# Odd and even tiles of an attention stage: row maxima, deviations, routing and two kinds of transposes in another order

## The chip, the cores and the metric

The program runs on one core of one Trainium2 chip. The metric is the time of one execution in device microseconds (us). Engines are named as in the profile: PE is TensorE (PEld its loads of weights), DVE is VectorE, ACT is ScalarE, POOL is GpSimd, SP issues DMAs. PE's clock has two levels, 2.4 GHz (1.00 in the profile's granted clock) and 1.2 GHz (0.50).

## The reference, cut to what matters

A block of a transformer over 2048 tokens of width 256: a modulated layer norm, attention of 16 heads within a sliding window, a second modulated layer norm, and a mixture of 16 experts (4 for each token) with a shared expert. What the change touches is this part:

```
scores = einsum(q, k) * SCALE ; scores = where(mask, scores, -inf)   # per chunk of 64 queries
attn   = softmax(scores) ; out = einsum(attn, v)
x  = x + ga * (out @ w_out.T)
h  = layernorm(x) * (1 + cb) + sb                                     # "h2" in the kernel
scores = abs((h @ ru_w.T) * silu(h @ rg_w.T)) ; probs = softmax(scores)
idx = top_k(probs + extra_bias, 4)                                    # experts of each token
y   = sum over the 4 experts of w * expert(h)  +  shared expert(h)
```

## The kernel before

The program has three stages, each written by hand engine by engine, with semaphores between the engines: `project_qkv` (0 to about 80 us), `attention_and_routing` (to about 312 us) and `experts_and_output`. The change lies in the second, whose loop runs over 16 tiles of 128 tokens, n = 0 to 15. Two neighbouring tiles make a pair, e = n // 2; the layer norm and the routing work on pairs, a part of them in the even and a part in the odd tile. On every engine the instructions are taken in the order in which they are written: an engine that waits holds up all that is written behind.

What one tile asks of the engines, by the names of the code:

- **Scores for the row maxima**: `scores(n, t, q)` on PE, four groups q of four heads, into the banks SB0 and SB1 by turns (a mask matmul, L1355, and four matmuls, L1358). DVE's `row_max` (L1109) reduces each group. Groups 0 and 1 of tile n + 2 are made at the end of tile n, groups 2 and 3 of tile n + 1 early in tile n. `scores(.., 2)` waits for the `row_max` of group 0, since it overwrites SB0, and `scores(.., 3)` for that of group 1.
- **Scores again, transposed**: `scores_t(n, t, q)` on PE (L1368, L1370) into TB0 and TB1, then ACT's `exps` (L967), then `weigh(n, q)` on PE (L1380), which multiplies with the values into the bank O.
- **The maxima, transposed**: `transpose_max` (L1386) into the bank Y, which first has to be read by `o_lo` (it waits for `oT_lo`); ACT's `max_out` and a DMA bring them to the next tile's mask.
- **The output of the tile before**, m = n - 1: DVE's `normalise` (L1118, L1122) reads O, PE's `transpose_o` (L1391) puts it into Y, ACT's `o_hi` and DVE's `o_lo` (L1127) split it into a high and a low part, `project_out` (L105) multiplies with the output's weights, and DVE's `residual` (L1137) and `moments` (L1147, L1148) add the input and take mean and variance.
- **Once for each pair**: DVE's `deviations` (twelve small operations on two numbers per partition, L112 to L119: an inverse square root), ACT's `normalise_x1` (L938), POOL's `modulate` (L803, L809), which makes the rows of h2; PE's `transpose_h2` (L1404, into the bank X), ACT's `h2_hi` (L943), DVE's `h2_lo` (L1161), PE's `router` (X), then `router_exp` parts 0 and 1 on ACT (L950, L953) and on DVE `route_scores` (L1173 to L1180), `route_probs` (L1187 to L1191), `route_choice` (L1199 to L1211: the best four experts). PE's `ranks` (L1418, L1419) counts rows per expert into X, DVE's `take_ranks` (L1220) reads that, `place` (L1227 to L1234) makes addresses, POOL's `weights` (L819 to L827) the routing weights, and POOL's `dispatch` sends the rows by indirect DMAs (L148).

In the kernel before, an odd tile does `deviations`, `route_probs`, `route_choice`, `ranks`, `take_ranks` and `transpose_h2`, and an even tile `place`, `h2_lo`, `route_scores` and `router`. After the last tile the same functions are called once more for the last pairs, outside of the loop; POOL's last 16 indirect DMAs close the stage.

Of the kernel before, what the change touches and what calls it, by code (L numbers as in the profile page):

```python
# [17 lines left out]
TILES = S_LEN // P  # L18
# [22 lines left out]
R_OPS, P_OPS, RP_OPS = 20, 4, 9  # L41
# [37 lines left out]
def runs(n, low, high=None):  # L79

    return not isinstance(n, int) or (n >= low and (high is None or n <= high))
# [625 lines left out]
def attention_and_routing(nc, A, T, ctx, own):  # L707
# [214 lines left out]
    def _(eng):  # L922
# [40 lines left out]
        def exps(n, q):  # L963
            eng.wait_ge(st_mm, 4 * n + q + 1)
            if runs(n, 1):
                eng.wait_ge(pv_mm, 4 * n + q - 3)
            eng.activation(prob[:, q, :], TB[q % 2][:, :], ACT.Exp, scale=SCALE).then_inc(exp_done, 1)  # L967
# [22 lines left out]
        def tile(n, t, e, i):  # L990
            even = t % 2 == 0
            ahead = runs(n, 0, TILES - 3)
            if even and runs(n, 4):
                h2_hi(e - 2)
            exps(n, 0)
            if ahead and not even:
                spread(n + 2, (t + 2) % 4, 0, e + 1)
            exps(n, 1)
            if even and runs(n, 0, TILES - 4):
                keys_on(e + 1, 0)  # L1000
            if runs(n, 1):
                o_hi(n - 1)
            if even and runs(n, 4):
                router_exp(e - 2, 0)
            if ahead and even:
                spread(n + 2, (t + 2) % 4, 0, e + 1)
            if not even and runs(n, 3):
                normalise_x1(e - 1, (t // 2 + 1) % 2)
            exps(n, 2)
            if runs(n, 1, TILES - 2):  # L1010
                max_out(n + 1, e + t % 2, (t + 1) % 2)
            if ahead:
                spread(n + 2, (t + 2) % 4, 1, e + 1)
            exps(n, 3)
            if even and runs(n, 0, TILES - 4):
                keys_on(e + 1, 1)
            if even and runs(n, 4):
                router_exp(e - 2, 1)
# [81 lines left out]
    def _(eng):  # L1100
# [180 lines left out]
        def tile(n, t, e, i):  # L1281
# [6 lines left out]
                row_max(n + 1, p2, 1)  # L1288
            if even and n >= 6:
                place(e - 3)  # L1290
            if not even and n >= 3:
                deviations(e - 1)
            if not even and n >= 5:
                route_probs(e - 2)
            if even and n >= 4:
                h2_lo(e - 2)
            if more:
# [3 lines left out]
                o_lo(m)  # L1301
            if even and n >= 4:
                route_scores(e - 2)
            if not even and n >= 5:
                route_choice(e - 2, (t // 2) % 2)
            if n >= 1:
                residual(m, tm, im, e if not even else e - 1)
                moments(m, tm, e if not even else e - 1)
            if not even and n >= 5:
                take_ranks(e - 2, X)  # L1310

        each_tile(tile)
# [26 lines left out]
    def _(eng):  # L1339
# [104 lines left out]
        def tile(n, t, e, i):  # L1444
# [11 lines left out]
            if more and n >= 1:  # L1456
                if not even:
                    eng.wait_ge(k_even, 2 * e + 2)
                if n == 1:
                    eng.wait_ge(kv_zero, 2)  # L1460
                scores(n1, t1, 2)
            scores_t(n, t, 1)
            if more and n >= 1:
                scores(n1, t1, 3)
# [16 lines left out]
                project_out(m)  # L1481
            scores_t(n, t, 3)
            weigh(n, 2)
            if not even and runs(n, 5):
                ranks(e - 2, par, X)
            weigh(n, 3)
            if runs(n, 0, TILES - 3):
                eng.wait_ge(q_spread, 2 * n + 6)
# [2 lines left out]
                if even:  # L1491
                    eng.wait_ge(k_even, 2 * e + 1)
                scores(n + 2, (t + 2) % 4, 0)
            if not even and runs(n, 3):
                if runs(n, 5):
                    eng.wait_ge(p_dve, P_OPS * (e - 2) + 1)
                transpose_h2(e - 1)
            if runs(n, 0, TILES - 3):
                scores(n + 2, (t + 2) % 4, 1)

        each_tile(tile)
        eng.wait_ge(res_done, LAST)
        transpose_o(LAST)
        project_out(LAST)
# [649 lines left out]
```

## Time and profile before

| what | value |
|---|---|
| median of 3 runs | 565.68 us (564.78 to 568.14) |
| the profiled execution: its time, its span | 565.25 us, 563.3 us |
| mean granted clock of PE | 0.944 |
| PE, PEld busy | 484.3 us (86%), 453.5 us (81%) |
| DVE, ACT, POOL busy | 396.6 us (70%), 299.6 us (53%), 290.9 us (52%) |
| the loop over tiles n = 5 to 14 | from 134.08 to 255.18 us of the span |

The profile gives one execution on the chip. Its timeline lists, for an engine, start and length of each instruction or run of equal instructions; in brackets stands how long the engine had been idle just before, and what ended that. PE's matmuls are pipelined: each begins before the one ahead of it has ended, so a distance between two starts is what a piece of work costs PE, and its busy time is a little more.

### The profile page before, as it was taken

The page shows a single profiled execution, that of the slowest core. Times are in us where ns is not written, and L with a number is a line of the kernel's source. Part 1 is how long each engine was busy: PE and PEld are TensorE (multiplying, and loading weights), DVE is VectorE, ACT ScalarE, POOL GpSimd, SP SyncE. Part 2 cuts the span into 40 slices and gives each one's busy share as a digit, 9 for nine tenths or more (in the row PEclk, how much of TensorE's full clock was granted, in tenths as well). Part 3 has the DMA queues.
Part 4 walks back from the last instruction along what each step waited for, and adds up shares of the span by engine and source line. Part 5 has one row for each costly group of instructions (what it writes and reads, how often), then busy time and mean ns, then how long its engine had stood idle before and what let it go on. Part 6 is the DMA issues. An engine that isn't in the chain of part 4 may idle for free. (4 is left out here: it accounts for less than half of the span.)

```text
span 563.3 us, 12213 instructions
## 1 busy us (share of the span) xinstructions
PE 484.3 (86%) x3491; PEld 453.5 (81%) x3491; DVE 396.6 (70%) x1103; ACT 299.6 (53%) x775; POOL 290.9 (52%) x331
## 2 busy tenths in 40 slices
PE   3797889999999998998430488999999999999996
PEld 1586879999989898897330377999999999999996
DVE  6869842566776868777762898867677776774575
ACT  2477757557565464723352564555556555553331
POOL 6356513010544546455675899544444444447993
PEclk9999899999999999999555599999999999999999
DMA  7567886877645536322857533433434344346951
GB/s 191 156 194 196 232 215 187 195 225 198 159 127 156 159 107 198 97 81 73 289 185 262 158 114 101 130 121 125 136 121 139 122 128 133 123 155 253 414 204 74
DMA packets 65653, 93.43 MB, mean 166 GB/s; under 512 B 12419, under 2 KB 50882, under 8 KB 64246
## 3 DMA queue, kind: packets, MB, share of 16 engines
q1 hardware_dynamic: 53336, 53.25, 34.9%
q0 software_dynamic: 9136, 32.53, 15.3%
q10 hardware_dynamic: 3118, 6.89, 4.1%
q8 instruction: 30, 0.49, 0.4%
q14 instruction: 33, 0.27, 0.2%
HBM read 57.77 MB, written 38.21 MB: 170 GB/s over the span
## 5 line engine op out<-in xcount | busy, mean ns | idle before, releaser
L1770 POOL DMA_INDIRECT ys_scr<-h,ids_st x59 | 60.8, 1031 | 67.5 <-DVE h L1824 65.2
L148 POOL DMA_INDIRECT xs_scr<-h,slot_u x64 | 63.1, 986 | 56.6 <-PE TB L1370 26.8
L105 PE MATMUL GU<-gu_hi,xT 128*128 x316 | 84.1, 349 | 1.9 <-DVE xT L1804 1.9
L1694 ACT ACTIVATE aT<-HT 88x256 fp32r<-88x256 f32 (+1 forms) x95 | 37.8, 399 | 65.8 <-PE HT L1930 65.7
L105 PE MATMUL YP<-dn_hi,aT 88*128 x316 | 67.0, 304 | 4.4 <-DVE aT L1809 3.8
L1816 DVE TENSOR_TENSOR h_act<-GU,g_act 128x176 f32<-128x176 f32 (+1 forms) x95 | 35.2, 370 | 47.4 <-ACT g_act L1687 47.2
L1380 PE MATMUL O<-raw,prob 128*128 128x99 f32 x512 | 67.4, 278 | 0.4 <-ACT prob L967 0.4
L1380 PEld LDWEIGHTS O<-raw,prob 128*128 128x128 f32 x512 | 62.5, 194 | 0.7 <-ACT prob L967 0.5
L967 ACT ACTIVATE prob<-TB 128x512 f32<-128x512 f32 x64 | 38.2, 596 | 46.7 <-PE TB L1370 45.9
L105 PEld LDWEIGHTS YP<-dn_hi,aT 88*128 88x128 f32 x316 | 47.6, 188 | 11.1 <-issue 7.8
L1687 ACT ACTIVATE g_act<-GU 128x176 f32<-128x176 f32 (+1 forms) x95 | 32.3, 341 | 42.5 <-PE GU L105 42.5
L105 PEld LDWEIGHTS GU<-gu_hi,xT 128*128 128x128 f32 x316 | 52.2, 192 | 2.3 <-issue 2.3
L1809 DVE TENSOR_TENSOR aT<-HT,aT 88x256 fp32r<-88x256 f32 (+1 forms) x95 | 42.0, 442 | 15.2 <-ACT aT L1694 5.7
L105 PE MATMUL GU<-lo,xT 128*128 x158 | 51.8, 328 | 0.0
L1920 PE MATMUL XT<-ident,x_st 128*128 128x128 f32 x190 | 37.2, 278 | 15.2 <-DMA x_st<-xs_scr 15.2
L1109 DVE TENSOR_REDUCE neg_m<-SB 128x4 f32<-128x512 f32 x64 | 42.1, 687 | 5.7 <-PE SB L1358 5.3
L105 PE MATMUL YP<-lo,aT 88*128 x158 | 44.2, 280 | 0.0
L1920 PEld LDWEIGHTS XT<-ident,x_st 128*128 128x128 f32 x190 | 26.7, 143 | 18.6 <-DMA x_st<-xs_scr 16.1
L1804 DVE TENSOR_TENSOR xT<-XT,xT 128x256 fp32r<-128x256 f32 x95 | 39.9, 421 | 0.2
L1358 PEld LDWEIGHTS SB<-dn_hi,gu_hi 97*128 97x128 f32 x240 | 36.3, 191 | 2.7
L1370 PEld LDWEIGHTS TB<-gu_hi,dn_hi 97*128 97x128 f32 x240 | 36.2, 191 | 2.7
L1930 PE MATMUL HT<-ident,h_act 128*88 128x128 f32 (+1 forms) x206 | 37.9, 272 | 0.0
(251 smaller groups left out, 1244.0 us busy)
## 6 DMA issues: line engine op xcount, KB each, us to landing
x_st<-xs_scr SPq DMA_DIRECT2D x79, 144.0 KB
planes<-ys_scr POOLq DMA_DIRECT2D x8, 1024.0 KB, 16.3
dn_hi<-q_scr SPq DMA_DIRECT2D x24, 256.0 KB, 4.1
dn_hi<-k_scr SPq DMA_DIRECT2D x48, 128.0 KB, 3.9
q_scr<-raw SPq DMA_DIRECT2D x8, 512.0 KB, 3.5
k_scr<-raw SPq DMA_DIRECT2D x8, 512.0 KB, 5.1
raw<-in_egu SPq DMA_DIRECT2D x8, 352.0 KB
raw<-in_x SPq DMA_DIRECT2D x16, 128.0 KB, 3.7
```

Of the source, the lines that this page charges most:

```text
L105: mm = eng.matmul(out, a, b, start=(i + j == 0), stop=(i == len(pairs) - 1 and j == 2))
L148: eng.indirect_dma_start(T["xs_scr"], bass.IndirectOffsetOnAxis(ap=T["slot_u"][:, par, t % 2, k:k + 1], axis=0), T["h2"][:, row, :], None) ...
L967: eng.activation(prob[:, q, :], TB[q % 2][:, :], ACT.Exp, scale=SCALE).then_inc(exp_done, 1)
L1109: eng.tensor_reduce(neg_m[:, p2, 4 * q:4 * q + 4], SB[q % 2][:, :].rearrange("p (h x) -> p h x", h=4), AX.X, ALU.max, negate=True).then_in ...
L1358: mm = eng.matmul(bank[:, hh * P:(hh + 1) * P], queries(n, t, 4 * q + hh), keys(par, 4 * q + hh, j), start=False, stop=True, skip_group_ch ...
L1380: mm = eng.matmul(O[:, head // 8, at:at + WIDE * VC], prob[:, q, hh * P:(hh + 1) * P], VW[:, bass.ds(HEADS * n + head, WIDE), :].rearrange ...
L1694: eng.activation(aT[0:rows, p2, 0, 0:k, :], HT[p2][0:rows, 0:k * P].rearrange("p (k x) -> p k x", k=k), ACT.Copy).then_inc(aT_hi, 1)
L1770: eng.indirect_dma_start(ys, bass.IndirectOffsetOnAxis(ap=ids_st[:, r:r + 1].bitcast(U32), axis=0), results(r % 8), None).then_inc(sent[q] ...
L1804: eng.tensor_tensor(xT[:, p2, 1, :, :], XT[p2][:, 0:D].rearrange("p (k x) -> p k x", k=KD), xT[:, p2, 0, :, :].bitcast(F32), ALU.subtract) ...
L1809: eng.tensor_tensor(aT[0:rows, p2, 1, 0:k, :], HT[p2][0:rows, 0:k * P].rearrange("p (k x) -> p k x", k=k), aT[0:rows, p2, 0, 0:k, :].bitca ...
L1920: mm = eng.transpose(XT[t % 2][:, k * P:(k + 1) * P], x_st[:, t, k * P:(k + 1) * P], ident[:, :])
L1930: mm = eng.transpose(HT[p2][0:rows, k * P:(k + 1) * P], h_act[:, p2, k * rows:(k + 1) * rows], ident[:, :])
```

## The change

No instruction is added or taken away in the loop, and none changes its shape. Seven functions are called at another place in their engine's order (`h2_hi`, `normalise_x1`, `deviations`, `route_probs`, `route_choice`, `transpose_h2`, `ranks`), and a wait moves with `transpose_h2`.

```diff
@@ ACT: tile(n, t, e, i)
+            exps(n, 0)
             if even and runs(n, 4):
                 h2_hi(e - 2)
-            exps(n, 0)
...
-            if not even and runs(n, 3):
-                normalise_x1(e - 1, (t // 2 + 1) % 2)
             exps(n, 2)
...
             if ahead:
                 spread(n + 2, (t + 2) % 4, 1, e + 1)
+            if not even and runs(n, 3):
+                normalise_x1(e - 1, (t // 2 + 1) % 2)
             exps(n, 3)
@@ DVE: tile(n, t, e, i), behind normalise, row_max 0 and 1, place
-            if not even and n >= 3:
-                deviations(e - 1)
-            if not even and n >= 5:
-                route_probs(e - 2)
             if even and n >= 4:
                 h2_lo(e - 2)
             if more:
...
                 o_lo(m)
             if even and n >= 4:
                 route_scores(e - 2)
-            if not even and n >= 5:
-                route_choice(e - 2, (t // 2) % 2)
+            if not even and n >= 3:
+                deviations(e - 1)
             if n >= 1:
                 residual(m, tm, im, e if not even else e - 1)
                 moments(m, tm, e if not even else e - 1)
+            if even and n >= 4:
+                route_probs(e - 2)
             if not even and n >= 5:
+                route_choice(e - 2, (t // 2) % 2)
                 take_ranks(e - 2, X)
@@ PE: tile(n, t, e, i)
                 scores(n1, t1, 2)
+            if even and runs(n, 4):
+                if runs(n, 6):
+                    eng.wait_ge(p_dve, P_OPS * (e - 3) + 1)
+                transpose_h2(e - 2)
             scores_t(n, t, 1)
...
             weigh(n, 2)
-            if not even and runs(n, 5):
-                ranks(e - 2, par, X)
             weigh(n, 3)
...
                 scores(n + 2, (t + 2) % 4, 0)
-            if not even and runs(n, 3):
-                if runs(n, 5):
-                    eng.wait_ge(p_dve, P_OPS * (e - 2) + 1)
-                transpose_h2(e - 1)
-            if runs(n, 0, TILES - 3):
                 scores(n + 2, (t + 2) % 4, 1)
+            if not even and runs(n, 5):
+                ranks(e - 2, par, X)
 
         each_tile(tile)
+        eng.wait_ge(p_dve, P_OPS * (PAIRS - 3) + 1)
+        transpose_h2(PAIRS - 2)
```

On PE, from the end of odd tile 9 into even tile 10. Before (SB0, SB1 are the banks of the scores, TB0, TB1 those of the transposed scores; L1418 and L1419 are `ranks`, L1404 is `transpose_h2`):

```order
L1380 MATMUL O<-raw,prob 128x99 x4
L1418 MATMUL X<-mask_e,tri 128x16
L1419 MATMUL X<-msum,tri 128x16
L1418 MATMUL X<-mask_e,tri 128x16
L1419 MATMUL X<-msum,tri 128x16
L1380 MATMUL O<-raw,prob 128x99 x4
L1355 MATMUL SB0<-mask_key,mask_qry 128x512
L1358 MATMUL SB0<-dn_hi,gu_hi 128x128 x4
L1404 MATMUL X<-ident,h2 128x128 x4
L1355 MATMUL SB1<-mask_key,mask_qry 128x512
L1358 MATMUL SB1<-dn_hi,gu_hi 128x128 x4
L1368 MATMUL TB0<-gu_hi,mask_key 128x512
```

The same place in the changed kernel, whose lines from here on have numbers smaller by one (L1417 and L1418 are `ranks`, L1403 is `transpose_h2`):

```order
L1379 MATMUL O<-raw,prob 128x99 x8
L1354 MATMUL SB0<-mask_key,mask_qry 128x512
L1357 MATMUL SB0<-dn_hi,gu_hi 128x128 x4
L1354 MATMUL SB1<-mask_key,mask_qry 128x512
L1357 MATMUL SB1<-dn_hi,gu_hi 128x128 x4
L1417 MATMUL X<-mask_e,tri 128x16
L1418 MATMUL X<-msum,tri 128x16
L1367 MATMUL TB0<-gu_hi,mask_key 128x512
L1369 MATMUL TB0<-gu_hi,dn_hi 128x128 x4
L1354 MATMUL SB0<-mask_key,mask_qry 128x512
L1357 MATMUL SB0<-dn_hi,gu_hi 128x128 x4
L1403 MATMUL X<-ident,h2 128x128 x4
```

`ranks` moved from ahead of the last `weigh` to behind both groups of scores, so it is the last thing of the odd tile, and `transpose_h2` moved into the even tile, behind `scores(.., 2)`.

On DVE, odd tile 9 from the row maxima on. Before (the rows of `deviations` begin with L112 and end with L119):

```order
L1191 TENSOR_TENSOR rt<-rt,esc 128x32
L1109 TENSOR_REDUCE neg_m<-SB0 128x4
L1109 TENSOR_REDUCE neg_m<-SB1 128x4
L1127 TENSOR_TENSOR oT<-Y,oT 128x256
L1199 MAX top8<-rt 128x8 x2
```

and at the end of the same tile, where the next tile's `normalise` (L1118) stands behind `take_ranks` (L1220):

```order
L1211 TENSOR_TENSOR msum<-msum,mask_e 128x16
L1137 TENSOR_TENSOR raw<-Y,x_res 128x256
L1147 BN_STATS ln2_st<-raw 128x6
L1148 BN_AGGR ln2_mv<-ln2_st 128x2
L1220 TENSOR_TENSOR rank_f<-X,iota_e 128x32
L1118 RECIPROCAL rden<-O 128x16
```

In the changed kernel that end reads

```order
L1209 TENSOR_REDUCE mask_e<-onehot 128x32
L1210 TENSOR_TENSOR msum<-msum,mask_e 128x16
L1211 TENSOR_TENSOR msum<-msum,mask_e 128x16
L1220 TENSOR_TENSOR rank_f<-X,iota_e 128x32
L1118 RECIPROCAL rden<-O 128x16
L1122 TENSOR_TENSOR o_n<-O,rden 64x256 x2
L1109 TENSOR_REDUCE neg_m<-SB0 128x4
```

so that the whole of `route_choice` (to L1211) stands behind `residual` and `moments`, directly ahead of `take_ranks`; the row maxima and L1127 now come ahead of `deviations`, and `route_probs` (L1187 to L1191) ends the even tile.

## Rows read from the trace of the kernel before

**Rows 1.** Busy time of a stretch: us, PE, PEld, DVE, ACT, POOL, PEclk, DMA share, GB/s

```profile
134.08:255.18 121.10, 114.05 (x912) 108.58 (x912) 93.25 (x305) 66.21 (x121) 58.85 (x91) 1.00 0.49 139
```

**Rows 2.** PE's timeline, tiles 9 and 10: start us, us, engine, line, operation, tiles, shapes

```profile
184.46 0.47 PE L1355 MATMUL SB<-mask_key,mask_qry 126*128 126x512 f32 x1
...
189.61 0.28 PE L1386 MATMUL Y<-ident,neg_m 128*16 128x128 f32 x1 [1.15 <-DVE oT L1127]
...
193.16 0.26 PE L1419 MATMUL X<-msum,tri 128*128 128x16 f32 x1
193.27 1.11 PE L1380 MATMUL O<-raw,prob 128*128 128x99 f32 x8
...
195.01 0.63 PE L1404 MATMUL X<-ident,h 128*128 128x128 f32 x4
...
196.10 0.45 PE L1368 MATMUL TB<-gu_hi,mask_key 127*128 127x512 f32 x1
...
196.78 0.45 PE L1355 MATMUL SB<-mask_key,mask_qry 126*128 126x512 f32 x1
...
206.14 0.48 PE L1355 MATMUL SB<-mask_key,mask_qry 126*128 126x512 f32 x1
```

**Rows 3.** DVE's timeline, tiles 9 to 11

```profile
183.62 1.29 DVE L1109 TENSOR_REDUCE neg_m<-SB 128x4 f32<-128x512 f32 x2
184.94 0.17 DVE L112 TENSOR_SCALAR ln_nw<-ln_mv 128x2 f32<-128x2 f32 x1
...
187.19 0.18 DVE L1187 TENSOR_REDUCE r_sm<-rt 128x2 f32<-128x32 f32 x1
...
187.94 1.28 DVE L1109 TENSOR_REDUCE neg_m<-SB 128x4 f32<-128x512 f32 x2
...
193.62 0.19 DVE L1220 TENSOR_TENSOR rank_f<-X,iota_e 128x32 f32<-128x32 f32 x1
194.42 0.26 DVE L1118 RECIPROCAL rden<-O 128x16 f32<-128x16 f32 x1 [0.61 <-PE O L1380]
...
195.62 1.38 DVE L1109 TENSOR_REDUCE neg_m<-SB 128x4 f32<-128x512 f32 x2
...
197.76 0.68 DVE L1161 TENSOR_TENSOR h2T<-X,h2T 128x512 fp32r<-128x512 f32 x1
...
206.40 0.26 DVE L1118 RECIPROCAL rden<-O 128x16 f32<-128x16 f32 x1 [1.22 <-PE O L1380]
```

**Rows 4.** ACT's timeline, tiles 9 and 10

```profile
187.31 1.09 ACT L938 ACTIVATE xn<-raw,ln_nm,ln_rs 128x256 f32<-128x256 f32 x2
...
190.09 1.13 ACT L961 ACTIVATE gu_hi<-dn_hi,half 97x1024 fp32r<-97x1024 f32 x1
...
195.67 0.60 ACT L943 ACTIVATE h2T<-X 128x512 fp32r<-128x512 f32 x1 [2.91 <-PE X L1404]
...
206.11 0.22 ACT L953 ACTIVATE rt<-rt 128x32 f32<-128x32 f32 x1
```

**Rows 5.** POOL's timeline, tile 11

```profile
215.82 1.28 POOL L809 TENSOR_TENSOR h<-h2t,mod 128x512 f32<-128x512 f32 x1 [0.56 <-DMA xs_scr<-h,slot_u]
```

**Rows 6.** Line L1210, 80 to 264 us: duration in ns, shortest, median and longest

```profile
L1210 DVE TENSOR_TENSOR msum<-msum,mask_e x6: 174/860/1153, 143.8 to 263.7; 128x16 fp32r<-128x16 f32 x6
```

**Rows 7.** Timelines of PE, DVE and POOL behind the last tile

```profile
264.87 0.38 PE L1418 MATMUL X<-mask_e,tri 128*128 128x16 f32 x1 [1.98 <-DVE msum L1211]
...
267.78 0.26 DVE L1118 RECIPROCAL rden<-O 128x16 f32<-128x16 f32 x1 [0.63 <-PE O L1380]
...
282.12 0.24 POOL L819 TENSOR_TENSOR rw<-rt,esc 128x32 f32<-128x32 f32 x1 [3.00 <-DVE msum L1211]
```

**Rows 8.** Two stretches of the first stage, as in rows 1

```profile
57.00:58.00 1.00, 1.00 (x4) 1.00 (x5) 1.00 (x2) 0.46 (x2) 0.92 (x2) 0.50 0.73 226
...
60.00:61.00 1.00, 1.00 (x10) 1.00 (x10) 0.43 (x1) 0.55 (x2) 0.47 (x1) 0.96 0.95 228
```

**Rows 9.** PE's timeline ahead of the first of them

```profile
56.99 4.48 PE L105 MATMUL QB<-gu_hi 128*128 128x256 f32 x24 [2.49 <-DVE gu_hi L558]
```

## The prediction

> **What bounds the kernel now.** I read the busy times by stretch first, then PE's timeline in the loop over tiles, then the timelines of the engines that PE waits for there. In the loop from tile 5 to tile 14 PE is busy 114.05 of 121.10 us [rows 1]: PE sets the pace, and all that can be won there is the 7.05 us in which it is idle. Five of these pauses, one in each odd tile, are like that of tile 9: `transpose_max` (L1386) waits 1.15 us for `o_lo` on DVE [rows 2], which stands behind the row maxima, and these behind `deviations` and `route_probs` (184.94 to 187.94 [rows 3]). That is 5.75 us; the 1.3 us left are mostly waits of `ranks` for `route_choice` in some odd tiles. So an order is good here if PE waits less under it, and a new wait of PE costs its whole length.
>
> I count in starts: PE's matmuls overlap, so the last one of a group ends about 0.15 us after the next one starts (193.16 + 0.26 against 193.27 [rows 2]). A removed pause of 1.15 us is therefore worth 1.30.
>
> **Even tiles, the main term.** `ranks` now ends the odd tile on PE, behind the last `weigh` and two groups of scores, while on DVE `take_ranks` still stands ahead of `normalise` and the next tile's first row maximum. From the moment at which PE goes on behind `ranks`, this follows: 0.15 us until its last matmul has ended, 0.04 to hand over, 0.19 for `take_ranks` (L1220), 1.20 from the start of `normalise` to the first row maximum (194.42 to 195.62 [rows 3]), 0.84 from that start to the matmul that waits for it (183.62 [rows 3] to 184.46 [rows 2]): 2.42 us. In this time PE has one group of transposed scores to do, 0.68 us (196.10 to 196.78 [rows 2]), then comes `scores(.., 2)`, which needs that maximum. **PE waits 1.74 us**, where before it had no wait: `take_ranks` was done before the last `weigh` had ended, and `normalise` began with the end of that. A gain from this move isn't possible; the least it can cost is 1.55 us, if `scores(.., 2)` starts as the first of the two reductions ends (half of 1.29 [rows 3], in place of 0.84).
>
> Next in the same tile, `router` follows `transpose_h2` with only two groups between, 0.38 + 2 x 0.68 = 1.74 us of PE. The path between is 0.63 (L1404 [rows 2]), 0.60 (ACT's `h2_hi`), 0.68 (DVE's `h2_lo` [rows 3, 4]) and three hand-overs of 0.04: 2.03. A wait of 0.29, between 0 and 0.5. The transposes themselves leave the odd tile and enter the even one: nothing in sum. Even tiles: **+2.03 us**.
>
> **Odd tiles.** The old wait goes: **-1.30**. Four things stand against it.
> - `route_probs` now ends DVE's even tile, and it needs the second `router_exp` of ACT, which ends at 206.33 (206.11 + 0.22 [rows 4]). Its four operations take 0.75 (187.19 to 187.94 [rows 3]), so DVE is free at 207.12, where `normalise` began at 206.40. The first row maximum comes 0.72 later, and `scores(.., 2)` waited for it already (0.84 behind it, as above): **+0.72**; 0 if ACT were earlier.
> - `normalise_x1`, 1.09 us for its two instructions [rows 4], now stands ahead of the last `exps`, behind the spreading of the queries (1.13 [rows 4]). From the end of the third group of transposed scores ACT does two exponentials of about 0.60, the maxima (0.2), the queries and the normalisation, some 3.4 us with overlaps; PE has 3.05 of work up to the last `weigh` (189.61 to 193.27 without 0.45 of `ranks` and 0.16 of overlap [rows 2]). **+0.4**, between 0 and 1.1.
> - `route_choice` now comes behind `residual`, and POOL's two `modulate` operations (1.28 each [rows 5]) start only behind the later `normalise_x1`. They matter, since L1210 lasts from 0.17 to 1.15 us, 0.86 in the median [rows 6], and the long ones end as the POOL operation ends. From the end of `normalise_x1`: 2 x 1.28, a pause of 0.4 to 0.56 [rows 5], L1210 and L1211, hand-overs, 3.3 to 3.4 us until `ranks` may start; PE gets there after 0.64 for the exponential and at most 2.45 for `weigh` and two groups of scores (193.27 to 196.10 less 0.38 [rows 2]), 3.1. **+0.3**, between 0 and 0.9. The Trainium skill, "SBUF — State Buffer", section "Who interferes with whom", says that VectorE's instructions with two inputs in SBUF and GpSimd's that read SBUF shut each other out, whoever starts first; the long L1210 agrees. By the page an operation of `route_choice` that starts just ahead of the second `modulate` would hold that up too, and by its lengths the sum below would come to about 1 us more. I leave it out of the sum.
> - The wait of `ranks` that some odd tiles had before is counted anew above: **-0.2** on average.
>
> Odd tiles: -1.30 + 0.72 + 0.4 + 0.3 - 0.2 = **-0.1 us**. The other side of each wait: SP issues nothing new and its stores of h2 wait for the same second `modulate`, about as late as before; `place` and POOL's `dispatch` move with the tile. `h2_hi` behind the first `exps` costs nothing: its transposes come later still.
>
> **Sum.** A pair costs +2.03 - 0.1 = +1.9. Five even tiles (6 to 14) and five odd ones (5 to 13) lie in the pattern: **+9.6**. Tile 4 has the wait of `router` alone (+0.3); tile 3 has a small old wait and the new order of ACT, about 0. Behind the loop, `ranks` of tile 15 still waits for `route_choice` as now (1.98 us, L1418 [rows 7]: its operations end with the same POOL work), but the last `weigh` is done by then, so `normalise` of tile 15 loses its pause of 0.63 [rows 7]. All that follows on DVE moves up with it, and POOL, which has waited 3.00 us at 282.12 for `route_choice` [rows 7], too: **-0.6**, at worst 0. Together +9.3 us on the profiled execution's 565.25, so 574.55. That execution lies 0.43 below the median of the runs, so the median comes to **575 us**, 1.6% more than 565.68.
>
> **Rivals.**
> - *TensorE's load alone decides (faster).* VectorE is busy 93.25 of 121.10 us [rows 1], and in even tiles it has pauses (1.22 at 206.40 [rows 3]) in which it could catch up. If the first row maximum after `ranks` came within PE's 0.68 us and the other waits stayed hidden, PE would lose none of its 7.05 us: 565.7 - 7.05 - 0.6 = 558 us. It decides at one point: whether `normalise` starts ahead of the end of `ranks`. Against it speaks the order on DVE: nothing behind L1220 starts before it. 6%.
> - *Half of it (within 1%).* The main term at its least, 1.55, no wait of `router`, the exponential and `ranks` in time: a pair costs 1.55 - 1.30 + 0.72 - 0.2 = +0.8; 565.7 + 3.9 - 0.6 = 569 us. For it speaks that three of the new waits are below 0.5 us and rest on sums of overlapping pieces. 13%.
> - *The clock falls in the new pauses (slower still).* In the first stage PE's clock was at 0.50 behind a pause of 2.49 us and back at 0.96 after some 4 us [rows 8, 9]; behind the pause of 1.98 it stayed low too [rows 7]. None of the five pauses of 1.15 did that, the stretch has 1.00 [rows 1]. The new pause, 1.6 as the profile counts, lies between. A fall of 4 us loses 2 us of PE's work; in each of the five even tiles that is 10 us: 585 us, and about 580 if every second one falls. 11%.
> - *The change doesn't do what it says:* `o_lo` waits for the last row maximum, and that for `scores(.., 3)`, which comes later through `route_probs`, so the old wait stays. Then +0.7 or so in each odd tile, and 578 us. 3%.
>
> **Chances.** The forecast as worked out has 67%; its own spread, from the bounds above, is 570 to 579 us. The range that holds 8 of 10 takes in most of the half case and half of the clock case: 568 to 581 us. A measurement of this kernel can tell 1% from no change. Slower by over 1% means above 571.3: nearly all of the forecast (64%), the clock and the kept wait (14%): 78%. Within 1%: the half case and the edge of the forecast, 16%. Faster by over 1%, below 560.0: 6%.
>
> **What would show it.** In the changed kernel's timeline of PE: L1385 without its 1.15 us pause in odd tiles; a pause of about 1.6 us ahead of the third group of scores (L1354) in tiles 6, 8, 10, 12 and 14, ended by L1109; on DVE L1220 starting as L1418 ends and `normalise` directly behind it; `normalise` in odd tiles some 0.7 us later behind the end of the last `weigh`; small pauses ahead of `router`, of the last `weigh` and of `ranks`. The same stretch, from the end of tile 4 to the end of tile 14, would be some 130.5 us instead of 121.10. Wrong would be the main term if `scores(.., 2)` of even tiles starts 0.7 us behind L1367 as now, and the sum if PE's granted clock drops below 1.00 in the loop.

## The result, and the profile after

The changed kernel takes 615.37 us (median of 10 runs, 607.34 to 622.21), beside 567.44 us (564.78 to 571.09) for the kernel before on the same chip: 1.080 times as long, with a 95% interval from 1.074 to 1.085. The forecast was 575, with a range to 581. (Ratios leave out executions more than 1.5% above the fastest of their kernel, while medians keep them, so a ratio can lie off the quotient of two medians where the clock is lost in some executions only.)

The profiled execution took 616.01 us, its span is 614.2. Two lines of its page, the span in 40 slices, busy tenths of PE and its granted clock in tenths:

```profile
PE   2788899999898989898975108899999999999996
PEclk9999859988677776868585558999999999999999
```

PE is busy for 86% of the span, as before, and it has no other work. The clock is what is new: from the eleventh to the twentieth slice, which are the loop from tile 6 on, it stands between five and eight tenths, where before it stood at nine (90% or more). The same stretch as in [rows 1], from the end of tile 4 to the end of tile 14, and its pieces (windows: length, busy time of PE, granted clock, DMA share, GB/s; the first row has all engines):

```profile
143.27:307.26 163.99, 150.49 (x913) 142.82 (x912) 93.25 (x309) 64.65 (x121) 58.75 (x91) 0.76 0.36 103
...
143.00:158.00 15.00, 13.36 (x104) 1.00 0.68 184
158.00:176.00 18.00, 16.65 (x77) 0.53 0.24 72
176.00:193.00 17.00, 14.48 (x111) 0.99 0.59 159
193.00:207.00 14.00, 14.00 (x65) 0.52 0.17 57
207.00:223.00 16.00, 14.60 (x115) 1.00 0.48 137
```

163.99 us instead of 121.10, and 0.76 of the full clock instead of 1.00. Every even tile from 6 to 14 has a stretch of 13.7 to 17.1 us at 1.2 GHz (five in all, from about 158.5, 193, 223.5, 257.5 and 288.5 us), and in the second of them PE is busy 14.00 of 14.00 us: it isn't idle while its clock is low. Each ends 1 to 3 us before the end of its tile, among the last `weigh`s.

Where they begin, in the timelines of PE, POOL and DVE from the end of tile 5 into tile 6 (start, length, engine, line, operation; in brackets the idle time before it and what ended it; `ranks` is L1417 and L1418 here, `scores_t` L1367 and L1369, `scores` L1354 and L1357):

```profile
156.94 0.28 PE L1417 MATMUL X<-mask_e,tri 128*128 128x16 f32 x1 [0.94 <-DVE msum L1211]
...
157.41 0.48 PE L1367 MATMUL TB<-gu_hi,mask_key 127*128 127x512 f32 x1
157.73 0.56 PE L1369 MATMUL TB<-gu_hi,dn_hi 97*128 97x128 f32 x4
159.63 0.80 PE L1354 MATMUL SB<-mask_key,mask_qry 126*128 126x512 f32 x1 [1.35 <-DVE neg_m L1109]
160.22 0.95 PE L1357 MATMUL SB<-dn_hi,gu_hi 97*128 97x128 f32 x4
...
154.43 1.29 POOL L809 TENSOR_TENSOR h<-h2t,mod 128x512 f32<-128x512 f32 x1
...
154.57 1.17 DVE L1204 TENSOR_SCALAR pk<-top8i 128x8 f32<-128x8 uint32 x1
...
157.59 0.19 DVE L1220 TENSOR_TENSOR rank_f<-X,iota_e 128x32 f32<-128x32 f32 x1 [0.70 <-PE X L1418]
157.70 0.25 DVE L1118 RECIPROCAL rden<-O 128x16 f32<-128x16 f32 x1
```

Two bare waits stand 1.3 us apart: 0.94 us ahead of `ranks`, then 1.35 us for the first row maximum. Behind the second, four matmuls take 0.95 us where four of the same shape took 0.56 ahead of it. Over tiles 4 to 14 the waits are these (groups by line: count, busy time, mean ns, idle time before them and its end):

```profile
L1354 PE MATMUL SB<-mask_key,mask_qry 126*128 126x512 f32 x42 | 22.4, 534 | 9.1 <-DVE neg_m L1109 9.1
...
L1385 PE MATMUL Y<-ident,neg_m 128*16 128x128 f32 x11 | 3.9, 351 | 0.0
L1417 PE MATMUL X<-mask_e,tri 128*128 128x16 f32 x10 | 2.5, 267 | 4.4 <-DVE msum L1211 4.4
```

The old wait for `o_lo` [rows 2] is gone (L1385: 0.0); 9.1 and 4.4 us of new ones stand in its place. That is 13.5 us of idle time, where PE was idle 7.05 us in tiles 5 to 14 [rows 1], so waits alone don't make 42.9 us.

The second wait isn't always needed. The clock fell at 223.6 us in tile 10 and at 288.4 in tile 14, behind the wait of `ranks` (0.62 and 0.94 us) and ahead of that for the maximum, as the slower `scores_t` of tile 14 shows:

```profile
287.88 0.28 PE L1417 MATMUL X<-mask_e,tri 128*128 128x16 f32 x1 [0.94 <-DVE msum L1211]
...
288.34 0.74 PE L1367 MATMUL TB<-gu_hi,mask_key 127*128 127x512 f32 x1
288.87 0.95 PE L1369 MATMUL TB<-gu_hi,dn_hi 97*128 97x128 f32 x4
290.57 0.80 PE L1354 MATMUL SB<-mask_key,mask_qry 126*128 126x512 f32 x1 [0.74 <-DVE neg_m L1109]
```

One fall has no wait ahead of it. In tile 4, where none stands ahead of `scores(.., 2)`, the clock falls behind `router`, which now follows the transposes closely (timeline, then windows):

```profile
132.82 1.51 PE L105 MATMUL X<-r_hl,h2T 128*128 128x32 f32 x12
134.18 0.44 PE L1390 MATMUL Y<-ident,o_n 128*128 128x128 f32 x2
134.46 1.55 PE L1379 MATMUL O<-raw,prob 128*128 128x99 f32 x8
...
134.00:136.00 2.00, 2.00 (x14) 0.70 0.87 223
136.00:138.00 2.00, 2.00 (x11) 0.50 1.06 191
```

The profiled execution also has one from 73.5 to 90.5 us, at the start of attention, where the code is unchanged; it makes tile 4 begin at 129.24 instead of 124.05 us. Of the 16 traces here three have a fall there, each at PE's wait for the first stage's last results: 1.93 us in this one, 3.13 in e5_split, 2.19 in e9_split_ranks. In 12 others that wait is 0.37 to 0.73 us and the clock stays up; the last is e12_split_filled, below.

### The profile page after: what moved, and what is told of

The parts are those of the page before. It is cut to its first block and busy times, and to the rows that moved or that the text cites. A ratio compares the mean times of both kernels' runs of the same rounds, so it can differ in the third digit from the quotient of the medians.

```text
span 614.2 us, 12213 instructions
## 1 busy us (share of the span) xinstructions
PE 527.9 (86%) x3491; PEld 494.3 (80%) x3491; DVE 392.6 (64%) x1103; ACT 297.9 (48%) x775; POOL 291.1 (47%) x331
## 3 DMA queue, kind: packets, MB, share of 16 engines
q1 hardware_dynamic: 53336, 53.25, 32.2%
## 5 line engine op out<-in xcount | busy, mean ns | idle before, releaser
L1379 PE MATMUL O<-raw,prob 128*128 128x99 f32 x512 | 77.4, 305 | 0.6 <-ACT prob L967 0.4
L1379 PEld LDWEIGHTS O<-raw,prob 128*128 128x128 f32 x512 | 72.6, 220 | 2.0 <-ACT prob L967 1.3
L1369 PEld LDWEIGHTS TB<-gu_hi,dn_hi 97*128 97x128 f32 x240 | 44.9, 233 | 3.6
L1357 PEld LDWEIGHTS SB<-dn_hi,gu_hi 97*128 97x128 f32 x240 | 43.0, 224 | 3.4
L1354 PE MATMUL SB<-mask_key,mask_qry 126*128 126x512 f32 x64 | 34.6, 541 | 11.2 <-DVE neg_m L1109 9.1
L1369 PE MATMUL TB<-gu_hi,dn_hi 97*128 97x128 f32 x240 | 40.4, 299 | 0.0
```

Of the source, the lines that this page charges most:

```text
L1357: mm = eng.matmul(bank[:, hh * P:(hh + 1) * P], queries(n, t, 4 * q + hh), keys(par, 4 * q + hh, j), start=False, stop=True, skip_group_ch ...
L1369: mm = eng.matmul(bank[:, hh * P:(hh + 1) * P], keys(par, 4 * q + hh, j), queries(n, t, 4 * q + hh), start=False, stop=True, skip_group_ch ...
L1379: mm = eng.matmul(O[:, head // 8, at:at + WIDE * VC], prob[:, q, hh * P:(hh + 1) * P], VW[:, bass.ds(HEADS * n + head, WIDE), :].rearrange ...
```

## The experiments

The theories were A, the clock: the new bare waits of TensorE bring it down, and the low clock is most of the loss; B, the clock too, but brought down by transposes and router standing close together; C, the waits and what they push back are the loss, and the clock only accompanies it.

### Filling the waits: e1_fill, e1_fill_maxima, e1_fill_ranks

The changed kernel, with matrix products into columns of Y that nobody reads, at one or both of the two waits:

```diff
+        def fill(count):
+            for _ in range(count):
+                eng.matmul(Y[:, 256:512]..., mask_qry[:, :], mask_key[0:MASKS, 0:P]..., start=True, stop=True)
...
             scores_t(n, t, 0)
+            if even and more and n >= 6:                 # e1_fill, e1_fill_maxima
+                eng.wait_ge(res_done, n - 1)
+                fill(9)
...
+            if not even and 5 <= n < TILES - 1:          # e1_fill, e1_fill_ranks
+                eng.wait_ge(res_done, n)
+                fill(6)
             if not even and runs(n, 5):
                 ranks(e - 2, par, X)
```

> The changed kernel with matrix products that nobody reads put where TensorE waits: six of them (128 rows, 256 columns each) ahead of ranks in odd tiles 5 to 13, nine ahead of scores(..,2) in even tiles 6 to 14. All waits for data stay, so the tiles can't be shorter for it by anything but the clock. Theory A (TensorE's clock is lost in these two new pauses): the granted clock stays at 1.00 through tiles 6 to 14 but for tile 4 (one fall, from about 135 us), and some 5 x 7 us go: 575 to 587 us. Theory B (the clock is lost because the rows' transposes and the router's small products now follow each other closely in the even tile): the falls stay and the time is 610 to 625 us. Theory C (the waits themselves and what they push back are the loss, and the lower clock only accompanies it): 612 to 625 us, with the clock now at 1.00 or not.

> The same with the nine products ahead of scores(..,2) of the even tiles alone; the pause of 0.6 to 0.9 us ahead of ranks stays bare. Theory A in the form that the longer pause (1.35 us, for the row maximum) is what costs the clock: as with both fillings, 575 to 587 us. In the form that the shorter pause is enough by itself: still five falls, 605 to 620 us. In the form that it takes both close together: 575 to 587 us as well. Theory B and C: 610 to 625 us.

> The same with the six products ahead of ranks alone; the pause of 1.35 us ahead of scores(..,2) stays bare. Theory A, the longer pause costs the clock: five falls remain, 605 to 620 us. It takes both pauses close together: 575 to 587 us. Theory B and C: 610 to 625 us.

Measured: with both 585.95 us, 1.031 [1.019, 1.042] of the kernel before; with the maxima's wait filled alone 585.75 us, 1.026 [1.014, 1.037]; with that of `ranks` alone 607.62 us, 1.066 [1.055, 1.077]. PE's timeline of e1_fill from tile 5 into tile 6 and its windows, then one wait of e1_fill_ranks and the windows behind it:

```profile
150.24 0.92 PE L1423 MATMUL Y<-mask_key,mask_qry 126*128 126x256 f32 x6
151.37 0.28 PE L1417 MATMUL X<-mask_e,tri 128*128 128x16 f32 x1 [0.21 <-DVE msum L1211]
...
152.55 1.28 PE L1423 MATMUL Y<-mask_key,mask_qry 126*128 126x256 f32 x9
154.06 0.50 PE L1354 MATMUL SB<-mask_key,mask_qry 126*128 126x512 f32 x1 [0.23 <-DVE neg_m L1109]
...
136.00:221.00 85.00, 80.36 (x627) 1.00 0.49 134
221.00:232.00 11.00, 11.00 (x54) 0.53 0.53 150
```

```profile
157.82 0.58 PE L1354 MATMUL SB<-mask_key,mask_qry 126*128 126x512 f32 x1 [1.34 <-DVE neg_m L1109]
...
154.00:158.00 4.00, 2.44 (x18) 1.00 0.87 220
158.00:169.00 11.00, 11.00 (x53) 0.53 0.18 66
```

The products end 0.2 us before the data are there, so no wait is shorter for anyone, and yet 29 us are gone. C falls, and so does B for the even tiles: transposes and router stand there as in the changed kernel, and no even tile from 6 to 14 loses the clock any more. What is left in e1_fill are two falls, one in tile 4 and one in tile 11, behind an unfilled wait of 0.76 us for a row maximum (waits of 0.76 to 0.77 us at this place in tiles 5, 7, 9 and 13 brought none). The longer pause is enough by itself (e1_fill_ranks: five of five). With the longer one filled no even tile fell (e1_fill_maxima), but the wait of `ranks` was long in two of them only (0.94 and 0.96 us, ahead of tiles 8 and 12); that it alone costs nothing is not shown, and tiles 10 and 14 of the changed kernel speak against it. The three falls of that run lie in odd tiles, behind waits of 2.08, 0.77 and 0.76 us for a row maximum.

These runs also give the waits their price at full clock. An even tile without a fall takes 13.76 us, from the start of one tile's first `scores_t` to the next (151.84 to 165.60), an odd one 12.83; before it was 11.44 and, in the mean of five, 12.78. From the end of tile 4 to the end of tile 14 e1_fill has 137.01 us, of which the fall in tile 11 is 4.0 (16.84 instead of 12.83): 133.0 without it, against 121.10. So, by these two profiled executions, **11.9 us of the 42.9 are waits, 31.0 the clock**.

### Parts of the change alone: e2_transposes, e3_ranks_late, e6_dev_late

```diff
# e2_transposes, against the kernel before (h2_hi also behind the first exps)
                 scores(n1, t1, 2)
+            if even and runs(n, 4):
+                ...
+                transpose_h2(e - 2)
...
-            if not even and runs(n, 3):
-                ...
-                transpose_h2(e - 1)
# e3_ranks_late, against e2_transposes: ranks from behind weigh(n, 2) to the tile's end
# e6_dev_late, against the kernel before: deviations from ahead of route_probs to behind o_lo,
#              normalise_x1 from ahead of exps(n, 2) to ahead of exps(n, 3)
```

> The kernel before with one part of the change: transpose_h2 of the pair stands in the even tile behind scores(..,2) instead of the odd tile's end, and ScalarE takes its result behind the first exponential. VectorE's order and ranks stay as before, so neither new pause is there. Theory A (pauses): no fall of the clock in the loop, within 3 us of the time before, 563 to 570 us. Theory B (transposes close ahead of router and transpose_o bring the clock down, as tile 4 of the changed kernel suggests, where no new pause stood): a fall in tile 4 and in most even tiles, 590 to 610 us. Between them: a fall in tile 4 alone, 570 to 576 us. Theory C: 563 to 570 us.

> The kernel of e2_transposes (VectorE's and ScalarE's order as before, transpose_h2 in the even tile) with ranks moved to the odd tile's end as well. VectorE finishes msum early in this order, so ranks has nothing to wait for; take_ranks follows ranks and holds up normalise and the first row maximum, so the pause ahead of scores(..,2) of the even tiles 6 to 14 should stand alone, at about 1.3 us, beside the old wait of 1.1 us for o_lo in the odd tiles. Theory A (the pause ahead of scores(..,2) costs the clock): five falls in the even tiles, 600 to 612 us. If the order of VectorE is needed for the falls: 575 to 582 us, the waits alone.

> One part of the change alone: the deviations behind o_lo (ahead of route_choice), and ScalarE's normalise_x1 behind the spreads; ranks, transposes, route_probs and residual as before. The wait of 1.15 us for o_lo goes. But msum comes no earlier (the same work stands ahead of it on VectorE), so ranks, which is now reached 1.15 us sooner, waits about 0.8 us for it. Wait gives way to wait: 563 to 566 us. If the part alone is a gain of the whole 1.15 us in each odd tile: 558 to 560 us. If the pause ahead of ranks costs the clock: 570 us and more.

e2_transposes: 571.81 us, 1.005 [1.001, 1.009]. Two falls in the profiled execution, in tile 4 and in tile 10, both without a wait ahead of them and both right behind `router`:

```profile
203.93 1.51 PE L105 MATMUL X<-r_hl,h2T 128*128 128x32 f32 x12
205.29 0.43 PE L1391 MATMUL Y<-ident,o_n 128*128 128x128 f32 x2
...
206.00:213.00 7.00, 7.00 (x35) 0.52 0.17 64
```

So B is a small part of the truth: two of six tiles, 3 and 6.5 us long. e3_ranks_late: 590.23 us, 1.044 [1.038, 1.050], below the 600 to 612 expected. The wait came alone and at its length, 1.34 to 1.35 us in each even tile, beside the old one of 1.15 us, but only three of the five brought a fall (13.5, 13.5 and 10.5 us). A wait of this size costs the clock often, not always.

e6_dev_late: 569.90 us, 0.995 [0.991, 0.999]. The ratio is that of the quicker half: six of the twelve executions took 562.5 to 567.5 us, six 572.3 to 581.0, the profiled one (572.34) among these. Wait gave way to wait as expected: none for `o_lo`, but 1.08 to 1.14 us ahead of `ranks` in every odd tile, and behind two of the five the clock fell (3.5 and 17 us). The half of the change that takes the old wait away is worth about half a per cent in that quicker half, and in the median of all executions nothing (569.90 beside 566.66), as `msum` comes no earlier.

### Taking the wait away instead of filling it: e7_take_late

```diff
             if even and n >= 6:
+                take_ranks(e - 3, X)
                 place(e - 3)
...
             if not even and n >= 5:
                 route_choice(e - 2, (t // 2) % 2)
-                take_ranks(e - 2, X)
+                if n == TILES - 1:
+                    take_ranks(e - 2, X)
```

> The changed kernel with take_ranks moved out of VectorE's way: from the odd tile's end to the even tile behind the first two row maxima. Ranks still waits 0.9 us for msum, but normalise and the maxima follow route_choice at once, so the pause of 1.35 us ahead of scores(..,2) shrinks to about 0.4 us with no product added. Theory A (it is this pause that costs the clock): the falls go but for one or two, 568 to 583 us, and if none were left about 570. If the pause ahead of ranks is enough, or the two together: still 600 us and more.

599.74 us, 1.058 [1.051, 1.065]: the expectation of 568 to 583 missed. The wait for the maximum did shrink, to 0.45 us in tiles 6, 8 and 14 (0.80 in tile 12), but four of the five even tiles still fell, as here in tile 8:

```profile
179.72 0.28 PE L1419 MATMUL X<-mask_e,tri 128*128 128x16 f32 x1 [0.94 <-DVE msum L1211]
181.51 0.80 PE L1356 MATMUL SB<-mask_key,mask_qry 126*128 126x512 f32 x1 [0.45 <-DVE neg_m L1109]
...
182.00:195.00 13.00, 13.00 (x60) 0.50 0.21 72
```

So the form of A in which the long wait decides is too narrow; the alternative put on record, that the wait of `ranks` is enough or the two together, is what came. In tiles 10 and 14 the clock fell at 212.1 and 277.0 us, as PE had just begun to wait for the maximum or earlier, so the 0.95 us of `ranks` came practically alone there; 0.94 and 0.96 with a filled wait behind it did not bring a fall (e1_fill_maxima). Why one did and the other not stays open.

### The same wait in the kernel before: e10_longer, e11_longer_filled, e13_pause_odd, e14_pause_even

Nothing is moved; idle operations on a scratch tile make DVE late, four ahead of `o_lo` in odd tiles (e10, e11) or six ahead of the first row maximum in odd (e13) or even tiles (e14). e11 has 14 unread products in PE's wait.

```diff
+            if even and 6 <= n < TILES - 1:              # e13: not even and 5 <= n
+                v = iota_e[:, 0:1, :]...
+                c = Chain(eng, pad, 3 * (n - 6))
+                for _ in range(6):
+                    c.mark(eng.tensor_tensor(ohs[:, :, :, :], v, v, ALU.mult)).wait()
             if more:
                 row_max(n + 1, p2, 0)
```

> The kernel before with four idle operations of VectorE (0.3 us each, on a scratch tile, nothing of the result) ahead of o_lo in odd tiles 5 to 13. Nothing is moved. TensorE's old wait for o_lo, 1.15 us, grows to about 2.4 us. The five waits alone cost 5 x 1.25 = 6 us: 572 us. Theory A in general form (a bare wait of TensorE costs its clock wherever it stands, the more often the longer it is): falls behind these waits in most of the five odd tiles, and 590 to 610 us. If it takes what stands behind the waits in the changed kernel's even tiles (transposes, router): no falls, 570 to 575 us.

> The same, with 14 matrix products that nobody reads (128 rows, 256 columns each, 0.14 us apart) put into that wait of TensorE. The wait for o_lo stays as long for everything else. Theory A: no falls there, 570 to 576 us. If the loss in the run without them is not the clock: the same time as that run.

e10_longer took 594.83 us, 1.047 [1.040, 1.053]; e11_longer_filled 597.22 us, 1.052 [1.045, 1.060]. The wait was mis-sized: the idle operations ran beside POOL's `modulate`, the slowest of them for 1.98 us instead of 0.29, so PE waited 4.0 to 5.3 us, and the 1.87 us of products left 2.3 to 3.5 us of it bare (e10: the operations' count, shortest, median and longest in ns; POOL and PE in tile 5; then PE of e11 there):

```profile
L1305 DVE TENSOR_TENSOR ohs<-iota_e x20: 281/293/1979, 141.6 to 265.1; 128x128 f32<-128x128 f32 x20
...
140.99 1.26 POOL L804 TENSOR_TENSOR h2t<-xn,mod 128x512 f32<-128x512 f32 x1 [19.93 <-ACT xn L939]
142.33 1.27 POOL L810 TENSOR_TENSOR h<-h2t,mod 128x512 f32<-128x512 f32 x1
...
144.92 0.38 PE L1392 MATMUL Y<-ident,neg_m 128*16 128x128 f32 x1 [3.96 <-DVE oT L1128]
```

```profile
145.03 0.28 PE L1392 MATMUL Y<-ident,neg_m 128*16 128x128 f32 x1 [2.27 <-DVE oT L1128]
```

Four of e11's five tiles still fell, and it tells nothing for or against filling. e10 shows that all five waits at this place brought the clock down too, for 3.5 to 7 us each.

> The kernel before with six idle operations of VectorE (0.3 us each, on a scratch tile) ahead of the first row maximum of odd tiles 5 to 13. Nothing is moved. TensorE gets a bare wait of about 1.9 us ahead of scores(..,2) there, the place in the tile at which the changed kernel waits in its even tiles; the wait for o_lo later in the tile stays. The waits alone: 5 x 1.9 = 9.5 us, 575 to 577 us. Theory A (a bare wait costs the clock wherever it is): falls in most of the five odd tiles, and 590 us and more. If they last as long as in the changed kernel's even tiles (13 to 17 us, some 7 us lost each): 605 to 612 us; if a fall outside the even tile is short (3.5 to 7 us, as behind the wait for o_lo): 583 to 595 us.

> The same six idle operations ahead of the first row maximum of even tiles 6 to 14 instead: the bare wait of about 1.9 us now stands ahead of scores(..,2) and the router of the even tile, where the changed kernel has it, with transposes and ranks where they were. Theory A: falls in most of the five even tiles. If the even tile's content behind the wait (router, then the long weigh of the tile) is what makes a fall last 13 to 17 us: 605 to 612 us, more than with the waits in odd tiles. If it takes the transposes moved there as well: short falls, 583 to 595 us.

e13_pause_odd: 588.85 us, 1.038 [1.035, 1.041]. e14_pause_even: 601.29 us, 1.063 [1.060, 1.065]. One tile of each, the wait and the clock behind it:

```profile
195.93 0.77 PE L1361 MATMUL SB<-mask_key,mask_qry 126*128 126x512 f32 x1 [2.02 <-DVE neg_m L1110]
...
195.00:209.00 14.00, 13.07 (x59) 0.51 0.46 127
209.00:226.00 17.00, 15.42 (x126) 1.00 0.36 106
```

```profile
180.62 0.50 PE L1361 MATMUL SB<-mask_key,mask_qry 126*128 126x512 f32 x1 [1.55 <-DVE neg_m L1110]
...
162.00:182.00 20.00, 16.94 (x132) 0.99 0.55 147
182.00:193.00 11.00, 11.00 (x55) 0.53 0.16 58
```

Both have five falls, each during its wait or at most 2.5 us behind, in a kernel whose order is the old one (in e13 the wait for `o_lo` is gone, so that of 2.0 us is the only one of its tile). That is A in its plain form. 601.29 us lies between the two ranges expected of e14, and its falls of 10 us between the lengths that these stood for. Of e14's 35 us, 5 x 1.54 = 7.7 are the waits. Its even tiles take 17.88 us; 11.44 and 1.54 leave 4.9 for each fall of 10 to 10.5 us. In odd tiles the falls last anything from 3 to 14 us behind waits of the same 2.0 us.

The count of falls against the waits at the head of the even tiles 6 to 14, one profiled execution each:

| kernel | bare wait of `ranks`, of the first maximum (us) | even tiles with a fall |
|---|---|---|
| changed | 0.62 to 0.94, 1.32 to 1.35 (0.74 in tile 14, behind the fall) | 5 of 5 |
| e1_fill_ranks | up to 0.21, 1.34 to 1.35 | 5 of 5 |
| e14_pause_even | none directly ahead, 1.52 to 1.55 | 5 of 5 |
| e7_take_late | 0.94 to 0.95, 0.1 to 0.80 (0.1 in tile 10, behind the fall) | 4 of 5 |
| e3_ranks_late | none, 1.34 to 1.35 | 3 of 5 |
| e1_fill_maxima | up to 0.96, 0.22 to 0.23 | 0 of 5 |
| e1_fill | up to 0.21, 0.22 to 0.24 | 0 of 5 |
| before | none, none | 0 of 5 |

### Versions that could beat both: e5_split, e9_split_ranks, e12_split_filled

```diff
# e5_split, against the kernel before: deviations in two parts of 5 and 7 operations
             if not even and n >= 3:
-                deviations(e - 1)
+                deviations_part(e - 1, 1)
...
                 moments(m, tm, e if not even else e - 1)
+            if even and n >= 2:
+                deviations_part(e - 1, 0)
# e9_split_ranks, against e5_split: ranks from behind weigh(n, 2) to behind weigh(n, 3)
# e12_split_filled, against e9_split_ranks: unread products ahead of the first scores
+        for i in range(10):
+            eng.matmul(Y[:, 0:256]..., mask_qry[:, :], mask_key[0:MASKS, 0:P]..., start=True, stop=True)
         eng.wait_ge(q_spread, 2)
```

> The kernel before with the deviations cut in two: the first five of their twelve operations (1.0 us) run at the even tile's end, where VectorE waits 1.2 us for the products anyway, the other seven in the odd tile as before. No wait is added, no step of TensorE moves. Without a fall of the clock: the wait of 1.15 us for o_lo in each odd tile shrinks to 0.2 us, six times 0.95, so 559 to 561 us against 566, the ratio about 0.99. If VectorE's chain is longer elsewhere (the halves wait for the moments at the even tile's end): 566 us.

> The kernel before with the deviations cut in two (five of their operations at the even tile's end, seven in the odd tile) and ranks behind the fourth weigh instead of the third. The cut takes the wait of 1.15 us for o_lo down to 0.16 us; ranks, which the cut alone made wait 0.3 to 1.3 us for msum, is reached 0.9 us later and should wait 0 to 0.4 us. So hardly a pause is left in tiles 5 to 14: 558 to 561 us, and by theory A fewer falls of the clock than with the cut alone, whose runs went from 559 to 588 us. If falls come without pauses, as in tile 4 of the changed kernel: the median stays at 565 to 571 us.

> The kernel of e9_split_ranks (deviations cut in two, ranks behind the fourth weigh) with ten matrix products that nobody reads ahead of the first scores of attention, where TensorE waits 0.5 to 2.2 us for the first stage's last results and the clock is lost in some executions (from 73 to 76 us of the span, for 7 to 17 us). Theory A: with that wait filled the fall at the start of attention goes, the median comes down from 566 to 560 to 563 us and the spread shrinks. If falls there do not hang on this wait: the same spread, 560 to 575 us.

e5_split: 559.40 to 588.06 us, median 570.96, too wide to be told from the kernel before (median 566.66). The wait for `o_lo` shrank to 0.16 us as expected, but in two tiles `ranks` waited 1.27 and 1.32 us, and behind one of these the clock fell for 13.5 us. e9_split_ranks: 566.34 us, from 559.92 to 575.40; its ratio is 0.992 [0.988, 0.996], its median that of the kernel before (566.91). Its loop is clean (1.00 throughout), but its profiled execution lost the clock at the start of attention, from 75.5 to 86 us, behind a wait of 2.19 us. With that wait filled, **e12_split_filled takes 561.5 us (559.04 to 569.37) beside 566.08, 0.991 [0.988, 0.994]**, the lowest median of all. Nine of its eleven executions took less than 563 us, where four of e9's twelve did; the two ratios can't be told apart, and one profile of each can't show that the filling is what made the difference. Its timeline there, and the clock from tile 4 to tile 14:

```profile
72.33 1.35 PE L1451 MATMUL Y<-mask_key,mask_qry 126*128 126x256 f32 x10
73.51 0.39 PE L1380 MATMUL SB<-mask_key,mask_qry 126*128 126x512 f32 x1
...
124.00:250.00 126.00, 123.10 (x985) 1.00 0.54 150
```

## Why the prediction was wrong, step by step

- **Which waits come and go: right.** The wait for `o_lo` went; those for the row maximum and of `ranks` came, at the places named and ended by what was named.
- **The main term: right, at its lower end.** From the start of PE's work behind `ranks` to `scores(.., 2)` it was 2.22 us (157.41 to 159.63) instead of 2.42, so the wait is worth 1.54 us where 1.74 was taken and 1.55 given as the least. From `transpose_h2` to `router` it was 2.04 us (130.78 to 132.82) for the 2.03 forecast. At full clock the even tile costs 13.76 - 11.44 = 2.32 us more; 0.38 of it are the transposes, which it took over from the odd tile, and 1.94 the waits, for +2.03.
- **Odd tiles: the sum of the waits was wrong, +0.43 us for -0.1.** At full clock the odd tile takes 0.05 us more than before (12.83 for 12.78) although the transposes, 0.38 us, have left it. The maximum's delay was right: 0.70 us for 0.72 (from the first `scores_t` of the tile to `scores(.., 2)` 1.61 us, 165.60 to 167.21 in e1_fill, where it was 0.91 before). The last `exps` cost nothing (0.4 taken). `ranks` waited 0.94 us, where 0.3 was taken and 0.9 the bound; this is the term that was mis-sized most. That `modulate` on POOL would stall `route_choice` was foreseen, but not which operation: L1204 stood from 154.57 for 1.17 us, until L809 had ended, with four operations of `route_choice` still to come, not the last but one (L1210) as in [rows 6]. The Trainium skill, "SBUF — State Buffer", "Who interferes with whom", says that whichever of the two instructions issues first keeps the shared ports for its whole length and the other one stands still; the trace agrees here: L809 had begun first, at 154.43 us, and L1204 ended as it did.
- **The sum of the waits: 2.5 us short, by the odd tiles.** At full clock the stretch would be 133.0 us instead of the 130.5 forecast. Had the clock held, that would be 565.7 + 11.9, some 578 us. It would be a little more without the fall in tile 4: where that tile kept its clock, tile 5 waited 1.94 to 2.27 us for its maximum (e1_fill_maxima, e1_fill_ranks, e7_take_late) instead of 0.71 to 0.77.
- **The clock: the step that failed.** The forecast's sum left PE's clock at 1.00 through the new waits, and it was 0.76 in the mean of the stretch, which cost 31.0 us. The right mechanism was a rival, with the wrong price and too small a chance. "A fall of 4 us loses 2 us" was taken from the first stage [rows 8], where the clock came back within 4 us [rows 8, 9]. In the even tiles a fall lasts 13.7 to 17.1 us, and the tile takes 18.92 to 20.87 us instead of 13.76 (12.37 for tile 14): 5.7 to 7.1 us each, 32.2 in all, less 1.2 that the odd tiles behind them gain, because the waiting engines have caught up. The chance of 11% leant on five waits of 1.15 us without a fall [rows 1]. But it weighed the new wait of 1.35 us by itself, and that stands 1.3 us behind another of up to 0.94, which the forecast had at 0.3; in tiles 10 and 14 the clock fell behind that first one.
- **The first tile and tile 4: not forecast.** Tile 4 begins 5.2 us later, for the fall at the start of attention, and is 4.0 us longer, 3.1 of them the fall behind `router` (15.42 us, 12.34 in e1_fill_maxima, where none is). With 42.9 for the tiles 5 to 14 and 1.2 less behind the loop that makes the 50.9 us between the spans. The gain of 0.6 us forecast behind the loop can't be told: e1_fill, in the same order, needs as long there as the kernel before (308.1 us).
- **Still open** is what sets the length of a fall. It was 10 to 10.5 us in even tiles with the old order (waits of 1.5 us), 13.7 to 17.1 in the changed kernel, 10 to 14 in e1_fill_ranks, and 3 to 14 in odd tiles behind waits of one size (e13_pause_odd). The transposes' new place is a candidate, with e2's two falls behind `router` for it, but no run shows that it is the cause. Open, too, is how short a wait is harmless.

## What to carry to other kernels

Where TensorE sets the pace at full clock, a bare wait of it that is new must be priced twice: by its length, and by the clock it may lose, which here cost 2.6 times as much. Read new waits in a row together, and take the price of a fall from a tile like the one in which it would come. A few unread products in the wait bought most of the clock back here, and showed in one run that it was the clock. In e9_split_ranks and e12_split_filled the late engine's work was spread so that hardly a wait was left, and the loop kept its clock.

## What the runs showed of the hardware

- Bare waits of 1.34 to 2.0 us cost TensorE its clock in 18 of 20 tiles (e1_fill_ranks, e3_ranks_late, e13_pause_odd, e14_pause_even). Shorter ones did so at times: 0.94 us of `ranks` by themselves in tile 14 of the changed kernel, not in tile 8 of e1_fill_maxima; waits of 1.08 to 1.14 us ahead of `ranks` did in two of five tiles (e6_dev_late), those of 1.15 us for `o_lo` in the kernel before in none.
- The low clock lasted on while PE was busy all the time (14.00 of 14.00 us at 0.52, from 193 us), up to 17 us in all. The Trainium skill, "TensorE: Matmul & The Clock Gate", "A second HAM failure mode: psum-queue depth-cycling", tells of a kernel in which TensorE idles between groups of products often enough for its clock to swing between the two levels; the trace agrees, the windows at 0.50 and 1.00 taking turns tile by tile.
- Falls also came with no wait at all, right behind the router's twelve narrow products (32 columns) in e2_transposes and in tile 4 of the changed kernel.
